# A two-layer decoder kernel: NF4 codes decoded in pairs on ScalarE and VectorE, and the last down product by seven blocks

## The chip, the cores and the metric

The kernel runs on one core of one Trainium2 chip. The metric is the device time of one execution in microseconds (us), as the median of three runs. A core has five engines that this text names: TensorE (PE, matrix products; its weight loads are shown as PEld), VectorE (DVE), ScalarE (ACT), GpSimd (POOL) and SyncE (SP, which here only issues DMAs). They run their own instruction streams in order and meet only at semaphores.

## The reference, cut to what matters

Six blocks run one after the other over 32 x 64 tokens of width 512, each with a residual sum and a LayerNorm behind it: attention with 32 heads of 16, cross-attention, a block-sparse feed-forward; then the same three kinds again. The change touches the sixth block, a gated feed-forward whose weights are 4-bit NF4 codes:

```python
def dequant_nf4(q, absmax, shape):
    w = NF4_CODE[q.reshape(-1)]
    w = w.reshape(-1, BLOCK) * absmax[:, None]
    return w.reshape(shape)
Wg = dequant_nf4(gate_q, gate_absmax, (M, HD))   # M = 1792, HD = 512
Wu = dequant_nf4(up_q, up_absmax, (M, HD))
Wd = dequant_nf4(down_q, down_absmax, (HD, M))
g = jnp.einsum('bsh,mh->bsm', x, Wg)
u = jnp.einsum('bsh,mh->bsm', x, Wu)
h = jax.nn.silu(g) * u
return jnp.einsum('bsm,hm->bsh', h, Wd)
```

Everything is in float32. A code is one of 16 values from -1 to 1.

## The kernel before, in words

**Order.** A planner (`Plan`) writes one list of steps. Every engine walks that same list and does its own share of each step, in order; semaphores with constant values join them. So what stands behind a waiting instruction on an engine is what the list puts there.

**Tiling.** The 2048 tokens are four groups of 512 (four tiles of 128). The last block (stage 5) has 7 sets of 256 inner columns; a task is one set for one group, so there are 28 tasks. A task has a step G1 and a step G2, and G1 of the next task stands ahead of G2 of this one:

- G1: PE makes four banks of gate and up products (pp, sc, pp, sc; each 4 products of 128x128 by 128x512). ACT takes the gate banks through Silu, DVE multiplies with the up banks into `hgate`.
- G2: PE makes four banks `ou` (one for each tile, 2 products each of 128x128 by 128x512); DVE adds each to the residual X (L1446).

Each of the four kinds of PSUM bank is a ring of two: PE may write bank n only when bank n-2 has been read.

**Dequantising.** A set needs three matrices of 128 x 1024 values (gate, up, down). For each, SP loads codes (int32, into SW) and scales (into AUX). DVE converts the codes to bf16 (L1228), starts the accumulator with one code (L1243), then for each of 14 more codes makes an equality mask (L1245) and adds mask times code to the accumulator (L1247); POOL multiplies by the scales (L927). These 16 pieces a matrix, 336 in all, are laid into the list by `place_dequantising`: 3 to each G1, 8 to each G2, and 96 already into the output steps D of stage 4 (second cross-attention, 4 sets by 4 groups), of which the last D has none. In stage 4 DVE and ACT also take turns in copying the projections out of PSUM (L1317 and L1318 on DVE).

**Blocks.** Stages 1 and 2 already make their second product by seven blocks: the four 256x256 quarters of each factor are combined into sums by POOL or DVE, and PE makes seven 256-wide products in place of eight. In stage 2 these are step F4, in parts of 2, 2, 2 and 1 banks (L1779).

Of the kernel before, what the change touches and what calls it, by code (L numbers as in the profile page):

```python
# [31 lines left out]
ALU = mybir.AluOpType  # L32
# [7 lines left out]
P = 128  # L40
# [17 lines left out]
                 0.44070982933044434, 0.5626170039176941, 0.7229568362236023, 1.0], np.float32)  # L58
FUTURE = -3.0e38
# [11 lines left out]
CODES_USED = [k for k in range(16) if CODE[k] != 0.0]  # L71
# [45 lines left out]
class Plan:  # L117
# [337 lines left out]
    def feed_forward_1(self, tasks):  # L455
        def g1(task):
            self.need(task)
            task.n = self.g1s
            self.g1s += 1
            task.g1 = self.add("G1", task=task)  # L460
            task.g1.gate = self.use("pp", ("act",), 2)
            task.g1.up = self.use("sc", ("dve",), 2)
            self.finish_norm()

        def g2(task):
            task.g2 = self.add("G2", task=task)
            task.g2.ou = self.use("ou", ("dve",), TILES)
            self.after(task)
            if task.last_group:
                self.finish_norm()  # L470

        g1(tasks[0])
        for i, task in enumerate(tasks):
            if i + 1 < len(tasks):
                g1(tasks[i + 1])
            g2(task)

    def place_dequantising(self):
# [7 lines left out]
        per_set = 3 * (len(CODES_USED) + 1)  # L486
        for i, s in enumerate(self.steps):
            limit = per_set if i < freed else 2 * per_set if i < self.steps.index(first) else FSETS * per_set
# [13 lines left out]
def decoder_kernel(nc, x_tok, x_T, ctx_T, pos, mask, hd_w, cross0_w, c1T, c2T, w1T, w2t, cross1_w,  # L502
# [9 lines left out]
    with ExitStack() as ctx:  # L512
# [25 lines left out]
        small = sb("small", [P, 152])  # L538
# [10 lines left out]
        masked = part(1)  # L549
        mx, sums, rinv = part(4, 8), part(4, 8), part(4, 8)  # L550
# [37 lines left out]
        hgate = OTf.rearrange("p (r c n) -> p r c n", r=2, c=2)  # L588
        dq = [AUX[:, 0:3072], W[:, 5120:8192], W[:, 0:3072]]
# [3 lines left out]
        dq_e = VBf[:, 512:1024].bitcast(BF16)  # L593
# [107 lines left out]
        s_dqe = sem("dq_equal")  # L701
        s_dqa = sem("dq_added")
        s_dqd = sem("dq_matrix_done")
        s_out = sem("out_stored")
# [21 lines left out]
        gate_tasks = [st.task for st in steps if st.kind == "G1"]  # L726
# [26 lines left out]

        per_matrix = len(CODES_USED) + 1

        @block.sync
        def _(sp):
# [31 lines left out]
            def load_codes(m):  # L789
                s, which = divmod(m, 3)  # L790
                if m:
                    sp.wait_ge(s_dqb, m)
# [47 lines left out]
            for st in steps:  # L840
# [38 lines left out]
                for p in range(*st.pieces):  # L879
# [3 lines left out]
                    if k == per_matrix - 1 and m + 1 < 3 * FSETS:  # L883
                        load_scales(m + 1)
# [11 lines left out]
        def _(pool):  # L896
# [3 lines left out]
            pool.wait_ge(s_init, 3)  # L900
# [17 lines left out]
            for st in steps:  # L918
                for p in range(*st.pieces):
                    m, k = divmod(p, per_matrix)  # L920
                    if k == per_matrix - 1:

                        s, which = divmod(m, 3)
                        acc = dq[s % 3][:, 1024 * which:1024 * which + 1024]
                        pool.wait_ge(s_dqe, (m + 1) * (2 * len(CODES_USED) - 1))
                        pool.wait_ge(s_dqs, 32 * (m + 1))
                        pool.tensor_tensor(acc, acc, dq_s, ALU.mult).then_inc(s_dqd, 1)  # L927

# [67 lines left out]
                if st.kind == "F3":  # L996
# [12 lines left out]
                    pool.tensor_tensor(t[:, 3, :], a12, t[:, 1, :], ALU.subtract).then_inc(s_hsum, 1)  # L1009
                if st.kind == "LS":  # L1010
# [6 lines left out]
        def _(act):  # L1017
# [31 lines left out]
            act.wait_ge(s_init, 3)  # L1049
            late = None  # L1050
            for st in steps:
# [131 lines left out]
                if st.kind == "G1":  # L1183
                    task = st.task
                    if task.n >= 2:
                        act.wait_ge(by_dve["sc"], gate_tasks[task.n - 2].g1.up[1].dve)
                    for c, u in enumerate(st.gate):
                        act.wait_ge(full["pp"], u.n + 1)
                        act.activation(silu[:, task.n % 2, c, :], bank("pp", u)[:, :],  # L1189
                                       ACT.Silu).then_inc(by_act["pp"], 1)  # L1190

        @block.vector
        def _(dve):
# [14 lines left out]
            dve.wait_ge(s_init, 3)  # L1208
            dve.tensor_copy(causal_b[:, :], causal[:, :]).then_inc(s_cb, 1)
            dve.tensor_copy(ident_h[:, :], ident[:, :]).then_inc(s_cb, 1)  # L1210
            chain = [0]
            other_half = [lane ^ 16 for lane in range(32)]

            def dequantise(p):

                m, k = divmod(p, per_matrix)
                s, which = divmod(m, 3)
                acc = dq[s % 3][:, 1024 * which:1024 * which + 1024]

                def link(ins):  # L1220
                    chain[0] += 1
                    ins.then_inc(s_dqe, 1)

                if chain[0]:
                    dve.wait_ge(s_dqe, chain[0])
                if k == 0:
                    dve.wait_ge(s_dqq, 16 * (m + 1))
                    dve.tensor_copy(dq_b, dq_q).then_inc(s_dqb, 1)  # L1228
                    return
                code = CODES_USED[k - 1]  # L1230
                if k == 1:
                    dve.wait_ge(s_dqb, m + 1)

                    if s >= 3:
                        if which < 2:
                            g1 = gate_tasks[GROUPS * (s - 2) - 1].g1
                            dve.wait_ge(full["pp"], g1.gate[1].n + 1)
                            dve.wait_ge(full["sc"], g1.up[1].n + 1)
                        else:
                            dve.wait_ge(full["ou"], gate_tasks[GROUPS * (s - 2) - 1].g2.ou[-1].n + 1)  # L1240
                    elif s:
                        dve.wait_ge(full["ou"], plan.set_done[n_sets - 3 + s])
                    link(dve.tensor_scalar(acc, dq_b, float(code), float(CODE[code]), ALU.is_equal, ALU.mult))  # L1243
                    return
                link(dve.tensor_scalar(dq_e, dq_b, float(code), None, ALU.is_equal))  # L1245
                dve.wait_ge(s_dqe, chain[0])
# [17 lines left out]
            for st in steps:  # L1264
# [170 lines left out]
                elif st.kind in ("D", "G2"):  # L1435
# [7 lines left out]
                    for i, u in enumerate(st.ou):  # L1443
# [4 lines left out]
                        if st.kind == "G2":  # L1448
                            pieces(st, i, i + 1 if i < 3 else 8)
                    if st.kind == "D":  # L1450
                        pieces(st, 0, 5)
                if st.kind == "LS":
# [10 lines left out]
                    if st.stage == 1:  # L1463
# [4 lines left out]
                        dve.wait_ge(s_held, 3 * (st.group + 1))  # L1468
                    for i in range(TILES):
# [41 lines left out]
                if st.kind == "G1":  # L1511
                    task = st.task
                    if task.n >= 2:
# [384 lines left out]
```

## Time and profile before

| | |
|---|---|
| runs | 3689.32, 3686.39, 3688.78 us; median 3688.78 |
| profiled execution, its time | 3690.2 us |
| its span, first to last instruction | 3688.4 us |
| granted TensorE clock, mean | 0.991 of full |
| PE busy | 3566.1 us (97%) |
| DVE busy | 2208.6 us (60%) |
| ACT busy | 904.4 us (25%) |
| POOL busy | 1055.7 us (29%) |

The time of a run holds 1.8 us more than the span. In the trace a float32 product shows as two instructions, so a bank of G1 is a row of x8, and rows of the timeline merge neighbours of one kind. The ends of matmuls are modelled; the distance from start to start is the better measure of what a piece of PE work takes.

### The profile page before, as it was taken

Reading aid. Unit: us, or ns where it says so; the run is one execution under the profiler, and the core shown is the slowest. Engines: PE = TensorE matmul, PEld = TensorE weight load, DVE = VectorE, ACT = ScalarE, POOL = GpSimd, SP = SyncE. Lnnn points to the kernel's source line nnn. Section 1 sums busy time; section 2 is a strip of 40 time slices with the busy share of each in tenths; the row PEclk is TensorE's granted clock in tenths of the full one; section 3 lists DMA queues with packets and bytes.
Section 4 is the critical chain, followed back from the end, with each engine's and each line's share of the span. In section 5 each row is a group of like instructions: output and inputs, shape, how many; then the busy total and the mean of one; then the engine's idle time right before and its main releaser. Section 6 shows DMA issues by size and latency. Waiting matters only on the chain. (4 is left out here: it accounts for less than half of the span.)

```text
span 3688.4 us, 42394 instructions
## 1 busy us (share of the span) xinstructions
PE 3566.1 (97%) x15852; PEld 2215.4 (60%) x15880; DVE 2208.6 (60%) x3665; ACT 904.4 (25%) x1822; POOL 1055.7 (29%) x1017
## 2 busy tenths in 40 slices
PE   7999999999999999999999799999999999999998
PEld 5665676676676677656666566566666654444443
DVE  6784444444444444456666877555553457999994
ACT  2443222222222222221111244323222222000000
POOL 4555443434434443312222445201111010000000
PEclk9999999999999999999999899999999999999999
DMA  4001000000000000100001000101000000111111
GB/s 182 30 1 40 1 29 1 29 1 29 29 1 29 1 29 4 35 12 12 24 12 41 22 13 1 45 6 33 12 28 1 6 12 12 35 34 35 34 29 46
DMA packets 83591, 89.98 MB, mean 24 GB/s; under 512 B 28320, under 2 KB 59424, under 8 KB 82752
## 3 DMA queue, kind: packets, MB, share of 16 engines
q1 hardware_dynamic: 83392, 87.28, 7.8%
q8 instruction: 131, 2.15, 0.2%
q14 instruction: 68, 0.56, 0.0%
HBM read 83.07 MB, written 4.19 MB: 24 GB/s over the span
## 5 line engine op out<-in xcount | busy, mean ns | idle before, releaser
L1544 PE MATMUL pp<-HT,W 128*128 128x512 f32 (+2 forms) x3904 | 1330.0, 493 | 28.9 <-DMA HT<-x_T 14.0
L1544 PEld LDWEIGHTS pp<-HT,W 128*128 128x128 f32 (+1 forms) x3904 | 632.5, 191 | 610.7 <-issue 597.1
L964 POOL TENSOR_TENSOR E<-E,small 128x512 f32<-128x512 f32 x256 | 264.6, 1055 | 1106.0 <-DVE small L1261 1106.0
L1544 PE MATMUL ou<-W,OT 128*128 128x512 f32 x896 | 405.3, 596 | 9.9 <-DVE X L1446 9.1
L936 POOL TENSOR_TENSOR SW<-SW,AUX 128x512 f32<-128x512 f32 x160 | 203.9, 1274 | 382.4 <-ACT SW L1041 382.3
L1544 PEld LDWEIGHTS ou<-W,OT 128*128 128x128 f32 x896 | 163.0, 190 | 205.3 <-issue 169.9
L1544 PEld LDWEIGHTS pp<-W,HT 128*128 128x128 f32 x2304 | 267.4, 192 | 17.2 <-issue 16.1
L1310 DVE TENSOR_TENSOR QT<-pp,AUX 128x512 f32<-128x512 f32 x128 | 88.1, 689 | 306.3 <-ACT SW L1041 306.3
L1544 PE MATMUL pp<-W,HT 128*128 128x128 f32 (+1 forms) x2304 | 269.8, 275 | 0.0
L1046 ACT ACTIVATE E<-E 128x512 f32<-128x512 f32 x256 | 160.3, 629 | 442.7 <-DVE E L1367 441.5
L1040 ACT ACTIVATE SW<-pp 64x512 f32<-64x512 f32 x160 | 95.2, 595 | 657.0 <-PE pp L1544 657.0
L1365 DVE TENSOR_REDUCE small<-sc 128x8 f32<-128x512 f32 (+1 forms) x256 | 176.0, 688 | 85.9 <-PE sc L1614 46.9
L1247 DVE SCALAR_TENSOR_TENSOR W<-VB,W 128x1024 f32<-128x1024 bf16 x168 | 205.9, 1225 | 5.8
L1367 DVE TENSOR_TENSOR E<-sc,small 128x512 f32<-128x512 f32 x256 | 177.1, 692 | 8.8
L1409 DVE TENSOR_TENSOR X<-X,ou 128x512 f32<-128x512 f32 x160 | 108.5, 678 | 121.6 <-PE ou L1698 121.6
L1446 DVE TENSOR_TENSOR X<-X,ou 128x512 f32<-128x512 f32 x208 | 140.2, 680 | 52.3 <-PE ou L1544 52.3
L1258 DVE TENSOR_REDUCE small<-E 128x8 f32<-128x512 f32 (+1 forms) x256 | 169.0, 660 | 3.2 <-ACT E L1046 3.2
L1123 ACT ACTIVATE PT<-tr 128x512 f32<-128x512 f32 x256 | 139.8, 594 | 126.8 <-PE tr L1643 125.9
L1189 ACT ACTIVATE PT<-pp 128x512 f32<-128x512 f32 x56 | 33.4, 597 | 538.6 <-PE pp L1544 538.6
L940 POOL TENSOR_TENSOR QT<-QT,SW 128x512 f32<-128x512 f32 x128 | 162.1, 1266 | 11.4 <-DVE QT L1310 1.5
L1247 DVE SCALAR_TENSOR_TENSOR AUX<-VB,AUX 128x1024 f32<-128x1024 bf16 x126 | 154.4, 1225 | 4.3
L1643 PE MATMUL tr<-ident,E 128*128 128x128 f32 x1024 | 140.2, 279 | 6.2 <-POOL E L964 6.0
(147 smaller groups left out, 4789.3 us busy)
## 6 DMA issues: line engine op xcount, KB each, us to landing
W<-cross_q SPq DMA_DIRECT2D x8, 1024.0 KB, 5.5
W<-cross_o SPq DMA_DIRECT2D x8, 1024.0 KB, 8.6
HT<-x_T SPq DMA_DIRECT2D x4, 1024.0 KB, 11.8
X<-x_tok SPq DMA_DIRECT2D x4, 1024.0 KB, 15.3
HT<-ctx_T SPq DMA_DIRECT2D x4, 1024.0 KB, 15.7
HT<-ctx_T SPq DMA_DIRECT2D x16, 256.0 KB, 4.9
out<-X SPq DMA_DIRECT2D x4, 1024.0 KB, 4.3
W<-w1T SPq DMA_DIRECT2D x7, 512.0 KB, 4.1
```

The costliest lines, as they stand in the source:

```text
L936: pool.tensor_tensor(sw3, sw3, sinv, ALU.mult).then_inc(s_swsin, 1)
L940: pool.tensor_tensor(dst, dst, sw3, ALU.add).then_inc(s_rope, 1)
L964: pool.tensor_tensor(e3, e3, rinv[:, n % 4, 0:blocks].unsqueeze(2).to_broadcast([P, blocks, 512 // blocks]), ALU.mult).then_inc(s_prob, 1)
L1046: act.activation(E[:, n % 4, :], E[:, n % 4, :], ACT.Exp, scale=SCALE[unit.task.kind]).then_inc(s_exp, 1)
L1123: act.activation(dst, src, ACT.Copy).then_inc(by_act["tr"], 1)
L1247: link(dve.scalar_tensor_tensor(out=acc, in0=dq_e, scalar=float(CODE[code]), in1=acc, op0=ALU.mult, op1=ALU.add))
L1258: dve.tensor_reduce(sums[:, n % 4, 0:blocks], blocked(E[:, n % 4, :], blocks), AX.X, ALU.add).then_inc(s_sum, 1)
L1365: dve.tensor_reduce(mx[:, n % 4, 0:blocks], blocked(ps[:, :], blocks), AX.X, ALU.max).then_inc(s_max, 1)
L1367: dve.tensor_tensor(blocked(e, blocks), blocked(ps[:, :], blocks), mx[:, n % 4, 0:blocks].unsqueeze(2).to_broadcast([P, blocks, 512 // blo ...
L1446: dve.tensor_tensor(X[:, tile, :], X[:, tile, :], bank("ou", u)[:, :], ALU.add).then_inc(by_dve["ou"], 1)
L1544: ins = pe.matmul(ps, lhsT, rhs, start=i == 0, stop=i == len(pairs) - 1)
L1643: ins = pe.transpose(ps[:, b * P:(b + 1) * P], E[:, n % 4, b * P:(b + 1) * P], ident[:, :])
```

## The change

- **Codes in pairs.** The 16 codes are 8 pairs (2k, 2k+1). ACT computes, for each pair, `odd * STEP[k] + CODE[2k]` over all 1024 elements (`odd` is the lowest bit of the code), with Identity, bias and scale; pair 0 goes straight into the accumulator, the others into one of three buffers in SUM. DVE makes a mask "code at least 2k" (L1335) and lets `copy_predicated` (L1338) overwrite the accumulator there. DVE extracts the lowest bits (`fetch_codes`, L1313) and multiplies with the scales (`scale_codes`, L1319); ACT converts the codes to bf16 (L1139). A matrix is now 8 pieces, 168 in all.
- **Placement.** G1 and G2 are cut into four parts each and interleaved. The pieces stand behind the bank reads of the parts of G2, 2, 2, 1 and 1 of them; none in G1. In stage 4 the D steps hold 1 and 2 pieces for each task, and 2 and 2 in the last set, 38 in all.
- **Down product by seven blocks.** G2 makes 7 banks of two 128x256 column halves each. POOL makes four sums of `hgate` for each task and four sums of the down matrix for each set. DVE reads 7 banks; two of them go to a held sum (`gate_held`), which three more adds bring into X before the last LayerNorm.
- **Small things.** 8 more memsets at the start; SP loads the scales of a matrix one piece order later; the LayerNorm steps stand at the end of a task's round.

```diff
-        per_set = 3 * (len(CODES_USED) + 1)
+        per_set = 3 * PAIRS
...
-                count = 3 if s.task.last_set else 2 if s.tiles[0] == 0 else 4
-            elif s.kind == "G1":
-                count = 3
+                count = 2 if s.task.last_set or s.tiles[0] else 1
             elif s.kind == "G2":
-                count = 8
+                count = (2, 2, 1, 1)[s.part]
...
-                        pool.tensor_tensor(acc, acc, dq_s, ALU.mult).then_inc(s_dqd, 1)
...
+            def pair_values(p):
...
+                if k == 0:
+                    act.wait_ge(s_odd, m + 1)
...
+                act.activation(dst, dq_odd, ACT.Identity, bias=even_code[:, k:k + 1],
+                               scale=float(STEP[k])).then_inc(s_pair, 1)
+                if k == 0:
+                    if m:
+                        act.wait_ge(s_pick, m * (PAIRS - 1))
+                    act.wait_ge(s_dqq, 16 * (m + 1))
+                    act.activation(dq_b, dq_q, ACT.Copy).then_inc(s_dqb, 1)
...
+            def fetch_codes(m):
...
+                dve.tensor_scalar(dq_odd, dq_q.bitcast(U16)[:, ::2], 1, None, ALU.bitwise_and).then_inc(s_odd, 1)
...
+                dve.tensor_tensor(accumulator(m), accumulator(m), dq_s, ALU.mult).then_inc(s_dqd, 1)
...
-                link(dve.tensor_scalar(dq_e, dq_b, float(code), None, ALU.is_equal))
-                dve.wait_ge(s_dqe, chain[0])
-                link(dve.scalar_tensor_tensor(out=acc, in0=dq_e, scalar=float(CODE[code]), in1=acc,
-                                              op0=ALU.mult, op1=ALU.add))
+                dve.tensor_scalar(dq_mask, dq_b, 2.0 * k, None, ALU.is_ge).then_inc(s_dqe, 1)
+                dve.wait_ge(s_dqe, n + 1)
+                dve.wait_ge(s_pair, m * PAIRS + k + 1)
+                dve.copy_predicated(accumulator(m), dq_mask, dq_pair[:, n % 3, :]).then_inc(s_pick, 1)
+                if k == PAIRS - 1 and m + 1 < 3 * FSETS:
+                    fetch_codes(m + 1)
...
-                    for i, u in enumerate(st.ou):
+                    pairs = ((h[:, 0, 0:256], w[:, 0, 0:256]), (s[:, 1, :], t[:, 1, :]),
+                             (h[:, 1, 0:256], w[:, 1, 0:256]), (s[:, 2, :], t[:, 2, :]),
+                             (s[:, 0, :], t[:, 0, :]), (h[:, 1, 256:512], t[:, 3, :]),
+                             (s[:, 3, :], w[:, 1, 256:512]))
+                    for k, u in enumerate(st.ou, 2 * st.part):
+                        a, b = pairs[k]
                         ps = take("ou", u)
-                        product(ps[:, :], [(hgate[:, task.n % 2, c, i * P:(i + 1) * P], w[:, c, :])
-                                           for c in range(2)]).then_inc(full["ou"], 1)
+                        if k == 1:
+                            pe.wait_ge(s_gsum, 4 * task.n + 4)
+                        fresh = k not in (2, 5, 6)
+                        for i in range(2):
+                            ins = pe.matmul(ps[:, i * 256:(i + 1) * 256], a[:, i * P:(i + 1) * P], b,
+                                            start=fresh and i == 0, stop=True, skip_group_check=True)
+                        ins.then_inc(full["ou"], 1)
```

On PE, in the middle of stage 5, one task's round before: four banks of the next task's gate (pp) and up (sc), then the four banks of the down product in one piece (x8 is counted here in products, 2 a bank).

```order
1443 L1544 MATMUL pp<-HT,W 128x512 x4
1444 L1544 MATMUL sc<-HT,W 128x512 x4
1445 L1544 MATMUL pp<-HT,W 128x512 x4
1446 L1544 MATMUL sc<-HT,W 128x512 x4
1447 L1544 MATMUL ou<-W,OT 128x512 x8
```

The same round now; VR and E hold the sums of `hgate` and of the down matrix.

```order
1621 L1662 MATMUL pp<-HT,W 128x512 x4
1622 L1928 MATMUL ou<-W,VR 128x256 x2
1623 L1662 MATMUL sc<-HT,W 128x512 x4
1624 L1928 MATMUL ou<-W,OT 128x256 x2
1625 L1928 MATMUL ou<-E,VR 128x256 x2
1626 L1662 MATMUL pp<-HT,W 128x512 x4
1627 L1928 MATMUL ou<-W,OT 128x256 x2
1628 L1928 MATMUL ou<-E,VR 128x256 x2
1629 L1662 MATMUL sc<-HT,W 128x512 x4
1630 L1928 MATMUL ou<-E,VR 128x256 x2
1631 L1928 MATMUL ou<-E,OT 128x256 x2
```

The one run of 8 down products became seven banks, of which never more than two stand together; between them stands one whole bank of gate or up.

On DVE, the down product's reads in the same region before (L1446 reads a bank, L1245 with L1247 is a piece):

```order
2668 L1446 TENSOR_TENSOR X<-X,ou 128x512
2669 L1245 TENSOR_SCALAR VB<-VB 128x1024
2670 L1247 SCALAR_TENSOR_TENSOR W<-VB,W 128x1024
2671 L1446 TENSOR_TENSOR X<-X,ou 128x512
2672 L1245 TENSOR_SCALAR VB<-VB 128x1024
2673 L1247 SCALAR_TENSOR_TENSOR W<-VB,W 128x1024
2674 L1446 TENSOR_TENSOR X<-X,ou 128x512
2675 L1245 TENSOR_SCALAR VB<-VB 128x1024
2676 L1247 SCALAR_TENSOR_TENSOR W<-VB,W 128x1024
2677 L1446 TENSOR_TENSOR X<-X,ou 128x512
```

And now (L1616 is the product of up and Silu, L1638 reads one or two banks, L1335 with L1338 is a lookup step, L1313 fetches the next matrix's low bits, L1319 scales the finished one):

```order
2431 L1616 TENSOR_TENSOR OT<-sc,PT 128x512
2432 L1638 TENSOR_TENSOR QT<-QT,ou 128x512 x2
2433 L1335 TENSOR_SCALAR VB<-VB 128x1024
2434 L1338 COPY_PREDICATED W<-VB,SUM 128x1024
2435 L1335 TENSOR_SCALAR VB<-VB 128x1024
2436 L1338 COPY_PREDICATED W<-VB,SUM 128x1024
2437 L1313 TENSOR_SCALAR SUM<-SW 128x1024
2438 L1638 TENSOR_TENSOR X<-X,ou 128x2x256 x2
2439 L1319 TENSOR_TENSOR W<-W,AUX 128x1024
2440 L1335 TENSOR_SCALAR VB<-VB 128x1024
2441 L1338 COPY_PREDICATED W<-VB,SUM 128x1024
2442 L1616 TENSOR_TENSOR OT<-sc,PT 128x512
```

Both banks of a part are read together, and the pieces stand behind them.

On ACT, in stage 4, the third task's second output step now holds two activations for one matrix's last pair and the next one's first, with the conversion behind them (L1109 is the exponential, L1215 the copy of the transposed probabilities PT that PE's next value product reads):

```order
951 L1109 ACTIVATE E<-E 128x512 x2
952 L1133 ACTIVATE SUM<-SUM,small 128x1024
953 L1133 ACTIVATE AUX<-SUM,small 128x1024
954 L1139 ACTIVATE VB<-SW 128x1024
955 L1215 ACTIVATE PT<-tr 128x512 x2
```

Before, the exponentials and the copy of PT stood next to each other there.

## Rows read from the trace of the kernel before

**Rows 1.** Page, part 1: busy time, share of the span, instructions.

```profile
PE 3566.1 (97%) x15852; PEld 2215.4 (60%) x15880; DVE 2208.6 (60%) x3665; ACT 904.4 (25%) x1822; POOL 1055.7 (29%) x1017
```

**Rows 2.** Windows: a stretch, then busy time by engine, clock, DMA.

```profile
3105.00:3570.00 465.00, 452.20 (x1043) 193.96 (x1044) 449.42 (x566) 28.15 (x48) 36.93 (x14) 1.00 0.12 33
```

**Rows 3.** Timeline, PE, one task's round: start, us, line, names, [idle before].

```profile
3206.46 3.60 PE L1544 MATMUL ou<-W,OT 128*128 128x512 f32 x8
3210.64 1.98 PE L1544 MATMUL ou<-W,OT 128*128 128x512 f32 x4 [0.59 <-DVE X L1446]
3212.84 1.98 PE L1544 MATMUL ou<-W,OT 128*128 128x512 f32 x4 [0.21 <-DVE X L1446]
3214.66 3.60 PE L1544 MATMUL pp<-HT,W 128*128 128x512 f32 x8
...
3228.39 1.88 PE L1544 MATMUL ou<-W,OT 128*128 128x512 f32 x4
```

**Rows 4.** Timeline, DVE, in that round.

```profile
3209.91 0.68 DVE L1446 TENSOR_TENSOR X<-X,ou 128x512 f32<-128x512 f32 x1
3210.51 0.42 DVE L1245 TENSOR_SCALAR VB<-VB 128x1024 bf16<-128x1024 bf16 x1
3210.96 1.22 DVE L1247 SCALAR_TENSOR_TENSOR W<-VB,W 128x1024 f32<-128x1024 bf16 x1
```

**Rows 5.** Waits of PE from 3065 to 3680: us in total, times, longest.

```profile
PE ou L1544 <- DVE X L1446: 12.8, 34, 0.7
```

**Rows 6.** Timeline, PE: stage 5's first bank, and its last two rounds.

```profile
3067.89 3.60 PE L1544 MATMUL pp<-HT,AUX 128*128 128x512 f32 x8
...
3639.24 7.07 PE L1544 MATMUL ou<-AUX,OT 128*128 128x512 f32 x16
...
3659.87 10.50 PE L1544 MATMUL ou<-AUX,OT 128*128 128x512 f32 x24
```

**Rows 7.** Timeline, PE, stage 2: two banks of F4, and what follows.

```profile
1704.52 1.07 PE L1779 MATMUL ou<-W,PT 128*128 128x256 f32 x4
1705.42 1.03 PE L1779 MATMUL ou<-W,SUM 128*128 128x256 f32 x4
1706.38 1.13 PE L1743 MATMUL sc<-E,AUX 16*128 16x256 f32 x8
```

**Rows 8.** Groups by form, DVE: count, then busy us and mean ns.

```profile
L1247 DVE SCALAR_TENSOR_TENSOR W<-VB,W 128x1024 f32<-128x1024 bf16 x168 | 205.9, 1225 | 5.8
...
L1245 DVE TENSOR_SCALAR VB<-VB 128x1024 bf16<-128x1024 bf16 x294 | 125.4, 427 | 5.8
...
L1362 DVE COPY_PREDICATED sc<-KR,small 128x512 f32<-128x512 uint16 x64 | 44.5, 695 | 132.1 <-PE sc L1625 132.0
...
L1204 DVE TENSOR_SCALAR W<-W 128x1024 f32<-128x1024 int32 x2 | 1.4, 694 | 5.8 <-DMA W<-pos 5.8
```

**Rows 9.** Groups by form, ACT: the exponentials, SBUF to SBUF.

```profile
L1046 ACT ACTIVATE E<-E 128x512 f32<-128x512 f32 x256 | 160.3, 629 | 442.7 <-DVE E L1367 441.5
```

**Rows 10.** Timeline, POOL and DVE, where POOL scales a matrix.

```profile
3198.63 2.85 POOL L927 TENSOR_TENSOR W<-W,AUX 128x1024 f32<-128x1024 f32 x1 [29.83 <-DVE W L1247]
3199.37 2.66 DVE L1243 TENSOR_SCALAR W<-VB 128x1024 f32<-128x1024 bf16 x1
```

**Rows 11.** One line's instructions, ns min/median/max: a block sum on POOL, stage 2.

```profile
L1007 POOL TENSOR_TENSOR SUM<-SUM,PT x28: 725/728/1054, 1628.9 to 2058.1; 128x256 f32<-128x256 f32 x28
```

**Rows 12.** Waits of PE from 2400 to 3068, in stage 4.

```profile
PE pp L1544 <- DVE QT L1318: 6.8, 3, 4.3
```

**Rows 13.** Timeline, stage 4: the PT copy on ACT, and PE's value product.

```profile
2730.61 1.09 ACT L1123 ACTIVATE PT<-tr 128x512 f32<-128x512 f32 x2
...
2734.22 1.89 PE L1677 MATMUL ou<-PT,VR 128*96 128x256 f32 x8
```

**Rows 14.** Timeline, DVE: statistics and normalising of the last group.

```profile
3677.43 2.47 DVE L1470 BATCH_NORM_STATS2 small<-X 128x6 f32<-128x512 f32 x4
...
3681.72 1.92 DVE L1480 TENSOR_SCALAR X<-X,small 128x512 f32<-128x512 f32 x4 [1.54 <-POOL small L1014]
```

More of the change, by code:

```diff
@@ L58, with exact_step @@
                  0.44070982933044434, 0.5626170039176941, 0.7229568362236023, 1.0], np.float32)
+def exact_step(low, high):
+    step = np.float32(np.float64(high) - np.float64(low))
+    for near in (step, np.nextafter(step, np.float32(9)), np.nextafter(step, np.float32(-9))):
+        if np.float32(low + near) == high:
+            return near
+    raise ValueError("no step leads from one code to the next")
+STEP = [exact_step(CODE[2 * k], CODE[2 * k + 1]) for k in range(8)]
 FUTURE = -3.0e38
@@ L70 @@
 STAGES = [(0, HD16, 1), (1, CROSS0, 8), (2, "ffn0", FSETS), (3, HD16, 1), (4, CROSS1, 4), (5, "ffn1", FSETS)]
-CODES_USED = [k for k in range(16) if CODE[k] != 0.0]
+PAIRS = 8
 class Use:
@@ L725, in decoder_kernel @@
         ffn_tasks = [st.task for st in steps if st.kind == "F1"]
-        gate_tasks = [st.task for st in steps if st.kind == "G1"]
+        gate_tasks = [st.task for st in steps if st.kind == "G1" and st.part == 0]
         cross0_first = next(t.n for t in cross_tasks if t.kind == CROSS0)
@@ L1182, in _ @@
                                        ACT.Copy).then_inc(by_act["tr"], 1)
-                if st.kind == "G1":
+                if st.kind == "G1" and st.part in (0, 2):
                     task = st.task
+                    u = task.gate[st.part // 2]
                     if task.n >= 2:
[L1186 to L1190, printed above, removed]
+                        act.wait_ge(by_dve["sc"], gate_tasks[task.n - 2].up[1].dve)
+                    act.wait_ge(full["pp"], u.n + 1)
+                    act.activation(silu[:, task.n % 2, st.part // 2, :], bank("pp", u)[:, :],
+                                   ACT.Silu).then_inc(by_act["pp"], 1)
+                if st.kind in ("D", "G2"):
+                    for p in range(*st.pieces):
+                        pair_values(p)
         @block.vector
@@ new lines, in _ @@
+                if st.kind == "G2":
+                    task = st.task
+                    at = task.group * TILES
+                    lower, upper = X[:, at:at + 2, :], X[:, at + 2:at + 4, :]
+                    held = gate_held[:, task.group]
+                    if st.part == 0:
+                        dve.wait_ge(by_dve["ou"], st.ou[0].dve - 1)
+                        if task.first:
+                            dve.wait_ge(s_xn, TILES * GROUPS * task.stage - TILES * (GROUPS - 1))
+                    parts = (held, held, lower[:, :, 0:256], upper[:, :, 256:512], upper[:, :, 256:512],
+                             upper[:, :, 0:256], lower[:, :, 256:512])
+                    for k, u in enumerate(st.ou, 2 * st.part):
+                        dst = parts[k]
+                        dve.wait_ge(full["ou"], u.n + 1)
+                        if k in (1, 4):
+                            dve.wait_ge(by_dve["ou"], u.dve - 1)
+                        src = blocked(bank("ou", u)[:, :], 2)
+                        if k == 0 and task.sub == 0:
+                            dve.tensor_copy(dst, src).then_inc(by_dve["ou"], 1)
+                        else:
+                            dve.tensor_tensor(dst, dst, src, ALU.add).then_inc(by_dve["ou"], 1)
+                    pieces(st, 0, 2)
@@ L1783, in _ @@
                     task = st.task
-                    if task.sub == 0:
+                    c, which = divmod(st.part, 2)
+                    if task.sub == 0 and st.part == 0:
                         turned(5, task.group)
-                    pe.wait_ge(s_dqd, 3 * task.sub + 2)
-                    mats = [dq[task.sub % 3][:, 1024 * m:1024 * m + 1024].rearrange("p (c n) -> p c n", c=KC)
-                            for m in range(2)]
-                    for c in range(2):
-                        for ring, u, w in (("pp", st.gate[c], mats[0]), ("sc", st.up[c], mats[1])):
-                            ps = take(ring, u)
-                            product(ps[:, :], [(w[:, k, c * P:(c + 1) * P], x_cols(5, k, task.group))
-                                               for k in range(KC)]).then_inc(full[ring], 1)
+                    pe.wait_ge(s_dqd, 3 * task.sub + which + 1)
@@ L1794, in _ @@
+                    w = dq[task.sub % 3][:, 1024 * which:1024 * which + 1024].rearrange("p (c n) -> p c n", c=KC)
+                    ring, u = (("pp", task.gate[c]), ("sc", task.up[c]))[which]
+                    ps = take(ring, u)
+                    product(ps[:, :], [(w[:, k, c * P:(c + 1) * P], x_cols(5, k, task.group))
+                                       for k in range(KC)]).then_inc(full[ring], 1)
                 if st.kind == "G2":
                     task = st.task
-                    pe.wait_ge(s_dqd, 3 * task.sub + 3)
```

210 lines of the change are left out of this document (139 added, 71 removed).

## The prediction

> **What bounds the kernel now.** I read the page's busy shares first: PE is busy in 97% of the span [rows 1], so a gain has to shorten PE's work or its waits. The table of windows then shows that stage 5 is special: in its middle 465 us VectorE is busy for 449 us [rows 2]. The timeline of one task's round there shows what the two do to each other. From one start of the down product to the next PE takes 21.93 us (3206.46 to 3228.39), and twice in it PE stands before a bank `ou` that DVE has not read [rows 3]. In the last rounds, where no decoding is left, the same round takes 20.63 us (3639.24 to 3659.87) [rows 6]. So a decoding round loses 1.30 us, and the waits, 34 at two a round, make 17 such rounds [rows 5]: 22.1 us. The list of waits says 12.8 us because the ends of matmuls are modelled; I go by starts. The cause is VectorE's load. A bank read keeps it 0.60 us (start to start) and a piece 0.45 + 1.22 = 1.67 us [rows 4]. Eleven pieces (at about 1.6, since two in 16 are short ones) and six reads or products are 17.6 + 3.6 = 21.2 us, more than PE's 20.63. Elsewhere stage 5 is pure PE time: 13.73 us of gate and up banks (3214.66 to 3228.39) and 6.90 us of down banks.
>
> **The change, part by part.**
>
> *Seven banks.* A bank of two 256-wide halves took 0.90 and 0.96 us from start to start in stage 2, the second of them with a change to another kind of product behind it [rows 7]. If the 256-wide products ran at half the time of the 512-wide ones it would be 3.43 / 4 = 0.86. I take 0.89 in the mean, 6.20 us for seven, against 6.90: 0.70 a task. PE's new round is 13.73 + 6.20 = 19.93 us. I sum to the end of the last gate and up bank (3659.87 before). Ahead of it lie the down products of 26 tasks now; after the change those 26 and four banks of the next: 26 x 6.20 + 3.6 = 164.8 for 26 x 6.90 = 179.4, **-14.6 us** (bounds: 0.86 gives -20, 0.96 gives -2).
>
> *VectorE.* A lookup step is a mask and a predicated copy. The masks before took 0.43 us with 16 bits in and out; the nearest row with a 32-bit side took 0.69 [rows 8]. Both sides are 16-bit now, so 0.43, with 0.69 as the other end. A predicated copy of 512 elements took 0.695; for 1024 the bounds are that and twice it, 1.39, and I take the 1.23 of the other 1024-wide operation that reads an accumulator [rows 8]. With the gap a step is 1.67 us as now (ends 1.15 to 2.1), but there are 7 a matrix instead of 14. Scaling comes to DVE (1.23) and so does the fetch of the low bits (0.69 to 1.23, I take 1.0). A round has 6 of 8 pieces: 5.25 x 1.67 + 0.75 x 2.2 = 10.4 us, and 7 bank reads and 2 products, 9 x 0.60 = 5.4. Together 15.8 us in a round of 19.93: VectorE is no longer the bound.
>
> Order decides too. At each reuse of a bank `ou` PE has other work between the bank's end and the write two banks later, at least two gate or up banks (6.9 us) and one of down. DVE's worst stretch there is two reads, two steps, a fetch and a scaling, 1.2 + 3.3 + 1.0 + 1.2 = 6.7 us, where 7.8 are to be had. So the 17 stalls go: **-22.1 us**. The margin is about 1 us at the fetch, over 2 us elsewhere.
>
> *ScalarE.* It gets 8 values and a conversion a matrix. A 512-wide activation took 0.63 [rows 9]; 1024 lies between that and 1.26, I take 1.06. That is 6.75 x 1.06 = 7.2 us a round beside two Silus, under half of it. Silu's place matters more: the first value of a matrix waits for DVE's fetch, and what stands behind it on ScalarE waits too. In stage 5 this meets PE once, where the last group's transposes before its first gate product stand behind such a pair and need their banks copied: about **+2 us**.
>
> *Stage 4.* PE lost 6.8 us in three waits for DVE's projection copies, one of them 4.3 [rows 12]. DVE's pieces per task fall from 6 of 1.6 us to 3 or 4 of about 2 us, so the two short waits go (2.5) and the long one halves (2.1): -4.6. But in the third task ScalarE's step is "last value, first value, convert" ahead of the PT copy. That copy started at 2730.61 in a like task, and PE wanted it at 2734.22 [rows 13]; behind a DVE step, a fetch and two activations (1.7 + 1.0 + 2.1, after two reads) it ends some 2.9 us too late. Net **-1.7 us** (+3 to -7).
>
> *POOL.* Four sums of 0.73 us a task [rows 11], 2.9 us and 2.9 more in a set's first task. It loses the scaling, 2.85 us a matrix [rows 10]. The sums start when the second product of `hgate` is there; PE wants them six banks (some 10 us) later. Hidden; without that cover 2.2 us a task. The eight memsets are hidden by the first load.
>
> *The end.* After the last up bank DVE has, in order: a product, two reads, a normalising (1.92 [rows 14]), a read, three held adds (2.0) and the statistics of the group before (2.9), which end 10.1 us in. Only then does it read the first two of the last seven banks; the rest follow at about DVE's pace, with one more normalising, to 17.9. Three held adds bring 20.0; from the statistics to the end of the span it was 11.0 us (3677.43 to 3688.4) [rows 14]. That is 31.0 where it was 28.5 (3659.87 to 3688.4): **+2.5 us**.
>
> **Sum:** -14.6 - 22.1 + 2 - 1.7 + 2.5 = -33.9. The profiled execution took 3690.2 us (span 3688.4 and 1.8 around it) and stands 1.4 over the median of the runs, so its successor is 3656.3 and a median 3654.9: I say 3655.
>
> **The rivals.**
>
> 1. *DVE still stalls PE in part.* POOL's work can hold DVE up: a DVE operation that starts inside POOL's scaling took 2.66 us and ended 0.55 after it, where a like one takes 0.69 [rows 8, 10]. POOL now runs four sums a task, three in a chain after a product, close to the reads and lookup steps. If all of it is lost, DVE's load is 15.8 + 2.9 = 18.7, still under 19.93, but the worst stretch passes the 7.8 us. With 0.5 us in 22 rounds it costs 11 us: 3666; with 1 us 3677. Waits of a lookup step for ScalarE's conversion do the same. For it: rows 10, and a margin of 1 us. Against: the margin is that narrow only at the fetch, once in eight pieces. Chance 0.22. The Trainium skill ("SBUF — State Buffer", section "SBUF: two separate sides") says that the port pair that GpSimd and VectorE share is an exclusive lock, held for a whole instruction, which speaks against moving the scaling to one engine while giving the other small sums; rows 10 agree with it.
>
> 2. *The lookup step is dear, and the kernel is slower.* The place is L1335 with L1338. VectorE binds again once a step costs 1.67 + (19.93 - 15.8) / 5.25 = 2.46 us, and the 34 us are eaten at another 34 / 22 / 5.25 = 0.3: from 2.76 us on the kernel is slower. A mask at the pace of the 1024-wide two-input operation (1.23 [rows 8]) with the upper 1.39 for the copy is 2.66 us with its gap, which gives about 3678; only a predicated copy at over 1.5 us goes past it. Against: the predicated copy in stage 1 ran no slower than other 512-wide ones (0.695) [rows 8]. Chance 0.06. In "VectorE: DVE Perf Modes" (section "The perf-mode tier table") the Trainium skill gives tensor_scalar its fastest mode on 16-bit data in SBUF; no row of this case has bf16 in and uint16 out.
>
> 3. *Seven 256-wide banks cost what eight did* (weight loads that don't hide), 0.99 us a bank: +17 us, 3672. Rows 7 speak against it. Chance 0.04.
>
> 4. *Better than forecast:* the waits of stage 4 go and ScalarE's two late places are covered: 3655 - 7 = 3648. Chance 0.10.
>
> **How the numbers follow.** The forecast itself has 0.58, with 3650 to 3661 as its own range from the bounds of bank, end and stage 4. Rival 4 takes the low end to 3645, rival 1 most of the high end: 3678 leaves out rival 2, a part of rival 1 and what I have not thought of. No change that can be told here is 0.2%, 7.4 us: 3681 to 3696. Beyond that are rival 2 and a little of the unforeseen: slower 0.06, same 0.04, faster 0.90.
>
> **What would show it.** In the changed profile: down banks at 0.86 to 0.90 us from start to start; rounds of stage 5 of 19.9 us with no wait of PE for DVE's bank reads; L1335 at 0.43 and L1338 at 1.23 us; ACT's 1024-wide values at 1.06; DVE under 85% busy in the middle of stage 5; one wait of PE for PT of about 3 us in stage 4; the end 31 us after the last up bank. I am wrong if waits "PE ou <- DVE" remain in most rounds, if L1338 is over 1.5 us, or if PE waits for the sums of `hgate`.

## The result, and the profile after

| | before | after |
|---|---|---|
| median of the runs | 3688.54 us (3686.39 to 3689.32) | 3654.44 us (3653.65 to 3655.17) |
| ratio | | 0.9908 [0.9891, 0.9926] |
| profiled execution, its span | 3690.2, 3688.4 us | 3654.93, 3653.0 us |

The kernel is 34.1 us faster; 33.9 were forecast. (The median of before is over four runs here, 3688.54; over the first three it was 3688.78.) The page's busy shares [rows 1] now read:

```profile
PE 3536.3 (97%) x16188; PEld 2285.3 (63%) x16216; DVE 2048.3 (56%) x3467; ACT 1099.5 (30%) x2011; POOL 1112.2 (30%) x1144
```

PE does 30 us less work at the same share of a shorter span. The window in the middle of stage 5 [rows 2]:

```profile
3105.00:3540.00 435.00, 432.90 (x1323) 249.83 (x1322) 354.90 (x448) 173.94 (x188) 86.41 (x105) 1.00 0.13 36
```

VectorE went from 97% to 82% of it, ScalarE from 6% to 40%, and PE is at 99.5%. One round on PE [rows 3], in the timeline:

```profile
3246.53 3.60 PE L1662 MATMUL pp<-HT,W 128*128 128x512 f32 x8
...
3255.99 3.60 PE L1662 MATMUL pp<-HT,W 128*128 128x512 f32 x8
3259.42 1.03 PE L1928 MATMUL ou<-W,OT 128*128 128x256 f32 x4
3260.28 1.03 PE L1928 MATMUL ou<-E,VR 128*128 128x256 f32 x4
...
3264.58 1.03 PE L1928 MATMUL ou<-E,VR 128*128 128x256 f32 x4
...
3266.31 3.60 PE L1662 MATMUL pp<-HT,W 128*128 128x512 f32 x8
```

It takes 19.78 us, with no wait in it. Less 13.73 for the gate and up banks that leaves 6.05 for seven down banks, 0.865 us each from start to start (3259.42 to 3260.28 is one). Of the 34 waits for X [rows 5] one is left, at the end. All of PE's waits from 3060 to the end, by what they were for:

```profile
PE ou L1928 <- DVE QT L1638: 4.2, 1, 4.2
PE tr L1830 <- ACT HT L1259: 1.7, 2, 1.4
PE ou L1928 <- DVE X L1638: 1.6, 1, 1.6
PE pp L1662 <- ACT HT L1259: 1.4, 2, 0.7
```

The first and third lie behind the last up bank. The new operations, first as one line's instructions (ns, least/median/most), then as groups by form (busy us, mean ns) [rows 8, 9]:

```profile
L1335 DVE TENSOR_SCALAR VB<-VB x147: 412/426/798, 2422.1 to 3520.8; 128x1024 uint16<-128x1024 bf16 x147
L1338 DVE COPY_PREDICATED W<-VB,SUM x84: 1300/1312/1716, 2944.8 to 3442.2; 128x1024 f32<-128x1024 uint16 x84
```

```profile
L1133 ACT ACTIVATE SUM<-SUM,small 128x1024 f32<-128x1024 uint16 x147 | 159.7, 1137 | 0.0
...
L1313 DVE TENSOR_SCALAR SUM<-SW 128x1024 uint16<-128x1024 uint16 x21 | 14.2, 677 | 0.0
```

Where the span's 35.4 us went, by three marks on PE. Stage 5 begins at 3067.84 (before 3067.89 [rows 6]), and stage 4 began within 0.1 us of before: nothing from stage 4. From there to the end of the last up bank it was 591.98 us and is 552.72 (3620.56): -39.3. From there to the end of the span it was 28.5 and is 32.4: +3.9.

Stage 4 has two waits behind ScalarE that weigh. The timeline at the first, and at the last group's:

```profile
2514.91 1.15 ACT L1133 ACTIVATE AUX<-SUM,small 128x1024 f32<-128x1024 uint16 x1 [3.46 <-DVE SUM L1313]
...
2516.91 1.06 ACT L1215 ACTIVATE PT<-tr 128x512 f32<-128x512 f32 x2
...
2518.03 3.37 PE L1795 MATMUL ou<-PT,VR 128*96 128x256 f32 x8 [2.05 <-ACT PT L1215]
2521.19 1.35 PE L1662 MATMUL pp<-HT,W 128*128 128x512 f32 x2
...
3041.07 2.17 ACT L1133 ACTIVATE SUM<-SUM,small 128x1024 f32<-128x1024 uint16 x2
3043.15 1.06 ACT L1215 ACTIVATE PT<-tr 128x512 f32<-128x512 f32 x2
...
3043.77 3.52 PE L1830 MATMUL tr<-ident,X 128*128 128x128 f32 x16 [2.90 <-ACT PT L1215]
```

In the first, ScalarE stands 3.46 us before the fetch, then does a value and the conversion, and only then copies PT. Behind the wait the value product takes 3.16 us from start to start, where the same eight matmuls otherwise take 1.73 (their modelled length is 1.89 [rows 13]). At the second place the transposes to the next value product take 3.31 us (3043.77 to 3047.08), where the kernel before took 2.33 behind a wait of 1.16.

The end, PE and then DVE:

```profile
3620.56 1.03 PE L1928 MATMUL ou<-E,VR 128*128 128x256 f32 x4
...
3626.07 1.13 PE L1928 MATMUL ou<-E,VR 128*128 128x256 f32 x4 [1.64 <-DVE X L1638]
3631.45 2.05 PE L1928 MATMUL ou<-AUX,OT 128*128 128x256 f32 x4 [4.25 <-DVE QT L1638]
3633.28 2.54 PE L1928 MATMUL ou<-E,VR 128*128 128x256 f32 x8
```

```profile
3626.05 1.90 DVE L1565 TENSOR_TENSOR X<-X,QT 128x512 f32<-128x512 f32 x3
3627.98 2.48 DVE L1568 BATCH_NORM_STATS2 small<-X 128x6 f32<-128x512 f32 x4
...
3630.64 1.45 DVE L1638 TENSOR_TENSOR QT<-QT,ou 128x512 f32<-128x512 f32 x2
3633.53 0.69 DVE L1638 TENSOR_TENSOR X<-X,ou 128x512 f32<-128x512 f32 x1 [1.44 <-PE ou L1928]
```

DVE does held adds and statistics while PE waits 4.25 us, as forecast; then the bank takes 1.83 us (3631.45 to 3633.28) instead of 0.87, and DVE in its turn waits for PE.

### The profile page after: what moved, and what is told of

It is laid out like the page before. It is cut to its first block, busy times and chain, and to the rows that moved or that the text cites. A ratio compares the mean times of both kernels' runs of the same rounds, so it can differ in the third digit from the quotient of the medians.

```text
span 3653.0 us, 43694 instructions
## 1 busy us (share of the span) xinstructions
PE 3536.3 (97%) x16188; PEld 2285.3 (63%) x16216; DVE 2048.3 (56%) x3467; ACT 1099.5 (30%) x2011; POOL 1112.2 (30%) x1144
## 4 chain that ended last, share of the span: by engine, by line
PE 90%; DVE 6%; issue 2%; ACT 1%; POOL 1%; DMA 0%; SPq 0%; DVEq 0%; POOLq 0%; another core or an unknown queue 0%; ACTq 0%
PE pp L1662 43%; PE ou L1816 11%; PE ou L1662 6%; PE sc L1662 5%; PE ou L1897 5%; PE ou L1928 5%; PE sc L1743 3%; PE tr L1761 3%; PE ou L1778 2%; PE ou L1795 1%; PE sc L1750 1%; PE sc L1732 1%; DVE small L1459 1%; PE sc L1861 1%; PE tr L1830 1%
## 5 line engine op out<-in xcount | busy, mean ns | idle before, releaser
L1662 PE MATMUL ou<-W,OT 128*128 128x512 f32 x640 | 285.4, 593 | 0.9 <-ACT OT L1248 0.6
L1109 ACT ACTIVATE E<-E 128x512 f32<-128x512 f32 x256 | 160.2, 629 | 404.1 <-DVE E L1461 402.8
L1662 PEld LDWEIGHTS ou<-W,OT 128*128 128x128 f32 x640 | 116.7, 190 | 125.3 <-issue 124.2
L1503 DVE TENSOR_TENSOR X<-X,ou 128x512 f32<-128x512 f32 x160 | 108.5, 678 | 121.7 <-PE ou L1816 121.7
L1215 ACT ACTIVATE PT<-tr 128x512 f32<-128x512 f32 x256 | 139.6, 593 | 119.1 <-PE tr L1761 119.1
L1133 ACT ACTIVATE SUM<-SUM,small 128x1024 f32<-128x1024 uint16 x147 | 159.7, 1137 | 0.0
L1761 PEld LDWEIGHTS tr<-ident,E 128*128 128x128 f32 x1024 | 115.5, 142 | 47.5 <-issue 46.2
L1248 ACT ACTIVATE OT<-ou 128x512 f32<-128x512 f32 (+2 forms) x256 | 125.0, 515 | 62.6 <-PE ou L1788 43.9
L1638 DVE TENSOR_TENSOR X<-X,ou 128x512 f32<-128x512 f32 x140 | 93.5, 685 | 72.7 <-PE ou L1928 70.7
```

Source lines behind the costliest of these rows:

```text
L1109: act.activation(E[:, n % 4, :], E[:, n % 4, :], ACT.Exp, scale=SCALE[unit.task.kind]).then_inc(s_exp, 1)
L1662: ins = pe.matmul(ps, lhsT, rhs, start=i == 0, stop=i == len(pairs) - 1)
L1761: ins = pe.transpose(ps[:, b * P:(b + 1) * P], E[:, n % 4, b * P:(b + 1) * P], ident[:, :])
```

## The experiments

Theory A, that of the prediction: VectorE's load and the order on it made the stalls, and the new decoding alone takes them away. Theory B: the stalls go because of the shape of the change (steps cut in four, banks interleaved), and the decoding matters little.

**The pair decoding alone.** G1 and G2 stand whole again, the down product has eight 512-wide products, no sums on POOL.

```diff
-            for part in range(3):
-                if following:
-                    g1(following, part + 1)
-                g2(task, part)
+            if i + 1 < len(tasks):
+                for part in range(4):
+                    g1(tasks[i + 1], part)
+                self.finish_norm()
+            for part in range(4):
+                g2(task, part)
...
-                count = (2, 2, 1, 1)[s.part]
+                count = (1, 1, 1, 3)[s.part]
```

> The changed kernel with the down product by eight again (four banks, no sums, no held part) and with G1 and G2 uncut, in the order of the kernel before: 4 gate and up banks, then 4 down banks in one run, the six pieces behind the four reads as 1, 1, 1 and 3. So of the change only the pair decoding is left. Theory A (VectorE's load made the stalls): the load falls from 21.2 us a round to 10.6 + 6 x 0.6 = 14.2, under PE's 20.6, so the 22 us of stalls go: 3666 to 3670 us, with at most one stall of 1 to 2 us every fourth round where the fetch and the scaling stand between two reads. Theory B (the alternation of reads and pieces inside one run of banks makes them, whatever the load): rounds stay at 21.9 us while there are pieces, 3688.

Measured: 3685.14 us (3680.95 to 3688.39), ratio 0.999 [0.998, 0.9999]. Theory A had promised 3666 to 3670 us, so by its time this is B. By its trace it is not: PE waits for X once in all of stage 5. PE's waits for ScalarE and for X in stage 5, a window, and two places on PE:

```profile
PE tr L1777 <- ACT HT L1222: 12.5, 2, 7.4
PE ou L1609 <- DVE X L1584: 0.8, 1, 0.8
```

```profile
3130.00:3150.00 20.00, 11.88 (x32) 6.14 (x31) 11.40 (x15) 6.44 (x8) 0.00 (x0) 0.74 0.21 54
```

```profile
3108.02 1.97 PE L1777 MATMUL tr<-ident,X 128*128 128x128 f32 x8 [5.06 <-ACT HT L1222]
3110.68 6.22 PE L1609 MATMUL pp<-HT,AUX 128*128 128x512 f32 x8 [0.69 <-ACT HT L1222]
...
3142.36 1.97 PE L1777 MATMUL tr<-ident,X 128*128 128x128 f32 x8 [7.43 <-ACT HT L1222]
```

PE waits twice for ScalarE's copies of the transposes to HT, which stand behind a first value, a conversion and more values. The gate bank behind the first wait takes 6.22 us, not 3.60.

**Decoding and cutting.** The pair decoding with the steps cut in four and interleaved as in the change, pieces 2, 2, 1 and 1, but still eight products: one down bank of two 512-wide products in each part, no sums on POOL.

```diff
-                s.ou = self.use("ou", ("dve",), 1 if part == 3 else 2)
+                s.ou = self.use("ou", ("dve",), 1)
```

> As the run before, but with G1 and G2 cut and interleaved as in the changed kernel, one down bank of eight products in each part, pieces 2, 2, 1, 1. Only the seven blocks are missing. Rounds of 13.73 + 6.87 = 20.6 us without stalls. Against the changed kernel: 26 x 0.81 + 0.8 x 4 less, so PE takes some 19 to 22 us more, and the end is 3 to 4 us shorter: 3654.4 + 16 = 3670. Theory A gives the same time as for the decoding alone, within 3 us; theory B gives at least 15 us between the two.

Measured: 3667.79 us (3666.39 to 3671.57), ratio 0.9944 [0.993, 0.9959]. That is 13.4 us over the changed kernel, which has only the seven banks more: the worth of the seven banks, with what they cost at the end. The 17 us between this kernel and the first could still be B's.

**ScalarE's copies first.** The kernel of the pair decoding alone, with one edit on ScalarE: in the first two tasks of stage 5 its values stand behind the copies of the transposes to HT.

```diff
                 if st.kind in ("D", "G2"):
-                    for p in range(*st.pieces):
-                        pair_values(p)
+                    if st.kind == "G2" and st.task.n in (0, 1) and st.part >= 2:
+                        kept += range(*st.pieces)
+                    else:
+                        for p in range(*st.pieces):
+                            pair_values(p)
+                if st.kind == "LNT" and kept:
+                    for p in kept:
+                        pair_values(p)
+                    kept = []
```

> The first experiment's kernel (pair decoding alone, 3685.1 us) with one edit: in the first two tasks of stage 5 ScalarE's values of the third and fourth part stand behind its copies of the transposes that follow, not ahead of them. Theory: the first kernel's missing 17 us, against the interleaved one's 3667.8, are those two waits of PE for ScalarE's copies (5.1 and 7.4 us, 12.5 in all) and the matmuls at half clock behind them. Then this kernel gives 3666 to 3671 and the granted clock of 3105 to 3150 is near 1.00. Rival: cutting and interleaving the steps is worth something in every round. Then only the 12.5 us or less come back, and the time is 3673 to 3680. If the waits are not the matter at all it stays at 3685.

Measured: 3665.51 us (3663.83 to 3668.56), ratio 0.9937 [0.992, 0.9954]. The same window, and PE at the first place:

```profile
3130.00:3150.00 20.00, 20.00 (x47) 8.69 (x47) 13.39 (x19) 10.19 (x11) 0.00 (x0) 1.00 0.20 53
```

```profile
3101.06 1.15 PE L1785 MATMUL tr<-ident,X 128*128 128x128 f32 x8 [0.25 <-ACT HT L1223]
```

The 19.6 us that came back are 12.0 of waits (12.5 to 0.5) and, at the first place, 3.3 more: from the transposes to the up bank it was 8.71 us (3108.02 to 3116.73) and is 5.37; two such places make 18.7. So the stalls for X go with the decoding alone, 24 us in all (3689.5 to 3665.5), and cutting and interleaving are worth nothing with eight products (3667.8 against 3665.5, the ranges overlap). They helped only while ScalarE's order stood as it was: with them PE's waits for HT are 1.7 us and not 12.5. Nothing is left for theory B here; the next kernel tests its other side.

**The old decoding with the new shape.** Equality masks and accumulations, 12 of the old pieces a round, scaling on POOL, seven banks, cut as after.

```diff
-                count = (2, 2, 1, 1)[s.part]
+                count = (4, 4, 2, 2)[s.part]
```

> The changed kernel (seven blocks, cut and interleaved parts) with the old decoding: equality mask, multiply and add, 16 pieces a matrix, scaling on GpSimd; 12 pieces a round (4, 4, 2, 2), since the block sums of the down matrix want a set finished before its first task. Theory A: VectorE has 12 x 1.6 + 9 x 0.6 = 24.6 us of work in each of 22 rounds where PE has 19.8, so PE stalls 4.8 us a round, 106 us: about 3760, slower than the kernel before. Theory B: the interleaved order hides the pieces, 3655 to 3670.

Measured: 3783.12 us (3782.21 to 3784.0), ratio 1.0255 [1.024, 1.0271]: slower than before. Waits of PE, and the window 3105 to 3500:

```profile
PE ou L1908 <- DVE X L1618: 87.4, 39, 3.5
```

```profile
3105.00:3500.00 395.00, 332.70 (x925) 181.83 (x924) 383.87 (x480) 20.70 (x35) 109.51 (x92) 0.94 0.11 32
```

VectorE at 97% binds: its load is 12 x 1.6 + 9 x 0.6 = 24.6 us in a round of 19.8. Over 22 rounds the load alone gives 106 us on top of 3654.4, 3760, as theory A had it; the other 23 us came with a granted clock of 0.94. Theory B, 3655 to 3670, is out, and with the old decoding seven banks in this shape are slower than eight were.

**The same pieces in one place.** The changed kernel, with six pieces behind the first pair of bank reads and none behind the others: VectorE's load is unchanged. ScalarE's values move with the pieces.

```diff
-                count = (2, 2, 1, 1)[s.part]
+                count = (6, 0, 0, 0)[s.part]
```

> The changed kernel with the same work, but the six pieces of a round all behind the first pair of bank reads (6, 0, 0, 0). Load alone (theory A in its pure form: 16 to 17 us of VectorE in a round of 19.8) gives no change, 3654. If the place counts as well: six lookup steps are 10.4 us, with fetch and scaling 12.3, and PE wants the bank of the third product 8.6 us after the second's end, so VectorE's read comes 3 to 5 us late in each of 22 rounds: 3720 to 3760.

Measured: 3795.66 us (3792.61 to 3797.03), ratio 1.0291 [1.0273, 1.0308], the dearest kernel of all and above the 3720 to 3760 expected, with VectorE at 60% in the middle. Waits of PE, the window, one wait in PE's timeline, and the read it is for on DVE:

```profile
PE ou L1928 <- DVE X L1638: 93.6, 23, 5.1
```

```profile
3105.00:3500.00 395.00, 332.95 (x916) 190.43 (x913) 238.13 (x310) 127.03 (x138) 52.56 (x73) 0.89 0.11 30
```

```profile
3336.67 3.60 PE L1662 MATMUL sc<-HT,W 128*128 128x512 f32 x8
3345.32 2.05 PE L1928 MATMUL ou<-E,VR 128*128 128x256 f32 x4 [5.06 <-DVE X L1638]
...
3352.74 1.03 PE L1928 MATMUL ou<-W,VR 128*128 128x256 f32 x4
...
3344.51 1.27 DVE L1638 TENSOR_TENSOR X<-X,ou 128x512 f32<-128x512 f32 x2
```

The read comes behind 12.2 us of decoding (3332.31 to 3344.51), 1.7 of them waits for ScalarE. From the end of the second bank (3331.51) to the write that wants this read PE has only 8.6 us of other work. Of the 141 us over the changed kernel 92 are the waits (93.6 less the 1.6 that it has itself). The three banks behind one take 7.42 us (3345.32 to 3352.74) instead of 5.16: 2.3 us at each of 23 waits is 52, about the other 49, and that is what the expectation lacked. A load above PE's round says that a stall must come; a load below it doesn't say that none does. There the longest stretch decides.

**Statistics later, at the end.** The second-last group's held adds and statistics move behind the first part of the last G2.

```diff
-            if part == 3:
+            if part == 3 and task is not tasks[-2]:
                 self.after(task)
...
+                if task is tasks[-1] and part == 0:
+                    self.after(tasks[-2])
```

> The changed kernel, with the held adds and the statistics of the last but one task (group 2) placed behind the reads of the first two down banks of the last task instead of ahead of them. VectorE's work is the same. After the last up bank the changed kernel takes 32.4 us; its PE waits 1.6 and 4.2 us for bank reads there, and VectorE in turn 1.44 + 0.78 + 0.17 + 0.36 us for banks. If the end is one chain of VectorE's work with these waits in it, they go and the time falls by 2.5 to 3 us: 3651.5. If VectorE's total alone sets it, no change.

Measured: 3653.48 us (3650.03 to 3658.6), against 3654.44. In the profiled execution the end is 32.6 us (3623.90 to 3656.5), as before the edit. The 4.25 us wait stands two banks later, the slow banks behind it too:

```profile
3636.70 2.04 PE L1930 MATMUL ou<-E,VR 128*128 128x256 f32 x4 [4.25 <-DVE X L1640]
3638.53 1.91 PE L1930 MATMUL ou<-E,OT 128*128 128x256 f32 x4
```

My theory that their place makes the end long fell: whichever bank stands behind them pays.

**Values ahead of the fetch, in stage 4.** ScalarE computes the values of the second output step already in the first; those that need a fetch which isn't there yet stand behind the PT copy.

```diff
+                if st.kind == "D" and st.tiles == [0, 1]:
+                    ahead = next(s.pieces for s in steps if s.kind == "D" and s.task is st.task and s.tiles == [2, 3])
+                    stop = next((p for p in range(ahead[0] + 1, ahead[1]) if p % per_matrix == 0), ahead[1])
+                    for p in range(st.pieces[0], stop):
+                        pair_values(p)
+                    kept = range(stop, ahead[1])
+                if st.kind == "T" and kept:
+                    if st.unit.first:
+                        for p in kept:
+                            pair_values(p)
+                        kept = ()
```

> The changed kernel, with ScalarE's values for the second output step of each stage 4 task computed in the first output step already, and a first value that would have to wait for a fetch kept until behind the copy of PT. VectorE's instructions are unchanged. Theory: the waits of PE for PT (2.05 us at 2518, 0.62 at 2998, 2.90 at 3044 where 1.16 stood before the change) come from these activations standing ahead of the copy. They go, but for about 1.2 at the last: 3654.4 - 4.3 = 3650. Rival: the copy is late because VectorE is late, and ScalarE only seems to be the cause: no change, or the wait turns up at the projection copies.

Measured: 3646.55 us (3644.88 to 3648.44), ratio 0.9884 [0.9867, 0.99]. PE near the start of stage 4, then ScalarE and PE at the two places:

```profile
2397.70 7.28 PE L1674 MATMUL pp<-W,HT 128*128 128x96 f32 x64
...
2510.20 1.09 ACT L1216 ACTIVATE PT<-tr 128x512 f32<-128x512 f32 x2 [1.78 <-PE tr L1773]
...
2513.81 1.89 PE L1807 MATMUL ou<-PT,VR 128*96 128x256 f32 x8
2515.54 7.03 PE L1674 MATMUL pp<-HT,W 128*128 128x512 f32 x16
...
3035.72 1.14 PE L1842 MATMUL tr<-ident,X 128*128 128x128 f32 x8 [0.83 <-ACT PT L1216]
...
3058.59 3.60 PE L1674 MATMUL pp<-HT,AUX 128*128 128x512 f32 x8
```

Stage 5 begins at 3058.59 in place of 3067.84, 9.2 us earlier. But the bank at 2397.70, ahead of every moved instruction, stood at 2399.50 in the changed kernel's profiled execution, so 1.8 of it are not the edit's, and 7.4 are; the medians differ by 7.9. At the first place the wait of 2.05 went and the product takes 1.73 us (2513.81 to 2515.54) in place of 3.16: 3.5 us. At the second the wait shrank by 2.07 and the transposes to the next value product take 2.33 in place of 3.31. That is 6.5 of the 7.4. I had expected 4.3, the waits alone.

**Both edits**, the last two diffs in one kernel.

> Both changes of place together. They act at different ends of the program, so the gains add: 3654.4 - 2.8 - 4.3 = 3647.3.

Measured: 3645.46 us (3645.18 to 3646.43), ratio 0.9881 [0.9866, 0.9895]. It beats the kernel before by 44 us and the changed one by 9, and can't be told from the edit on ScalarE alone.

## Why the prediction was right, and where it missed

- **The bound and the 17 stalls (-22.1), with +2 for a value that comes late.** Right. Between the two marks 39.3 us went; 26 x 6.053 + 3.46 = 160.8 for 179.4 are the banks, 18.6, so the rest is 20.7, where 22.1 - 2 = 20.1 was forecast. PE's wait for the late value is there too, 1.7 us where 0.5 stood in the kernel before. Decoding alone, once ScalarE's order is mended, gives 24 us; the old decoding in the new shape gives none of it.
- **The margin at the banks `ou`.** The conclusion held, the reason given for it did not. The prediction says that between a bank's end and the write two banks later PE has at least two gate or up banks and one of down, 7.8 us. Between the end of the third down bank and the start of the fifth (3260.28 to 3264.58) stand one down bank and one up bank, 4.3 us. What makes it enough is that DVE reads both banks of a part ahead of its pieces, so the pieces have to fit between the end of a part's second bank and the write that waits for the next part's first: 3255.99 to 3264.58, 8.6 us. With six pieces in that stretch the stall came, 5.1 us.
- **The bank (-14.6).** The mis-sized term: 0.865 us and not 0.89, the 256-wide products at half the time of the 512-wide ones. The gain is 18.6, inside the bounds (by the same sum 0.96 gives 0.8 and 0.86 gives 19.4, not 2 and 20); the row with a change of product behind it in stage 2 [rows 7] was a poor guide.
- **VectorE's costs.** Mask 0.426 us (0.43 forecast), predicated copy 1.31 (1.23, bounds 0.695 to 1.39): just under twice the 512-wide one. The fetch took 0.68, below my range of 0.69 to 1.23, and left the margin of the worst stretch wider than I had it.
- **ScalarE.** 1.137 us for a value (1.06), within bounds.
- **Stage 4 (-1.7).** This step failed: it gave nothing. The gain on projection copies came, and more than the 4.6 forecast: the 6.8 us of waits [rows 12] became one of 1.8, and the slow bank behind the longest (5.21 us from start to start for 3.43) went with it, some 7 us. The loss behind ScalarE was the mis-sized term, 6.4 us for 2.9. I had counted "last value, first value, convert" ahead of one PT copy. The wait there was 2.05 us, but two plain values stand ahead of the last group's PT copy too, 2.90 us where 1.16 stood before, and behind both waits PE ran slowly for a while, which I had priced at nothing. With ScalarE's order mended the stage gives 7.4 us.
- **The end (+2.5).** 32.4 us, where I said 31.0. Up to the first late read it went as forecast (10.1 us in, 3630.64). From there I worked it out at DVE's pace; behind the 4.25 us wait the banks ran at 1.83 us, and DVE stood 1.44 + 0.78 + 0.17 + 0.36 us before them.
- **Rival 1** has its mechanism in the trace, and PE lost nothing by it. POOL's sum and VectorE's copy at one time (least times 0.72 and 1.30 us):

```profile
3149.88 1.76 POOL L1050 TENSOR_TENSOR E<-W 128x256 f32<-128x256 f32 x1
...
3149.37 1.72 DVE L1338 COPY_PREDICATED W<-VB,SUM 128x1024 f32<-128x1024 uint16 x1
```

  Both are longer where they meet, and the sum ends 0.55 us behind the copy. The Trainium skill ("SBUF — State Buffer", section "SBUF: two separate sides") has the two engines' port pair as an exclusive lock; these rows agree. The predicated copy's mean is 1.37 and its least 1.30, the mask's 0.47 and 0.41: some 0.7 us a round, where more than 3 are free.
- **Rivals 2 and 3** were out by their own rows: a step of 1.78 us and not 2.76, a bank of 0.865 and not 0.99. Rival 4's 3648 became possible only with another order on ScalarE.

The medians differ by 34.1 us and the profiled spans by 35.4, since the profiled execution of before lay 1.7 over its median and that of after 0.5. That the total came out within 1 us is in part luck, misses that cancelled: in the span -4.0 (bank) and -0.6 (stalls) against +1.65 (stage 4) and +1.4 (end). One slip ahead of the prediction: the kernel before had 73 and not 96 of its pieces in stage 4, 263 being left for 24 rounds. No term used the number.

## What to carry to other kernels

Moving work to an idle engine is not free where that engine also copies for the critical one: list what stands behind each added instruction, for each of its places, and put what must wait for a third engine behind the copies. Compare load with the round first, then the longest stretch between two reads with what PE has to do in the meantime; the second decides even at 60% load. Price a wait of several microseconds at more than its length.

## What the runs showed of the hardware

- **The clock after a wait.** Behind waits of PE of 5.06 and 7.43 us (decoding alone), 4.25 us (the end) and 2.05 and 2.90 us (stage 4) the next matmuls take up to twice their time: a bank of gate products 6.22 us for 3.60, a down bank 1.83 us for 0.87. The granted clock is 0.55 from 3108.0 to 3116.7 in the kernel with decoding alone and 0.57 from 2518 to 2521 in the changed one, near half, which is 1.2 in place of 2.4 GHz; a few microseconds later it is 1.00 again (3116.8 to 3125.0). It cost 3.3 us at one place, some 50 us over a whole kernel with 23 waits. The kernel before had one such place itself. The length alone does not decide: in the kernel with early values a wait of 2.67 us was followed by matmuls at full speed (granted clock 1.00). What tells the two apart stays open. The kernel before, then the one with early values:

```profile
3006.89 5.37 PE L1544 MATMUL pp<-HT,W 128*96 128x512 f32 x8 [4.25 <-DVE QT L1318]
...
2999.34 3.67 PE L1674 MATMUL pp<-HT,W 128*96 128x512 f32 x8 [2.67 <-DVE QT L1424]
```

- A 1024-wide predicated copy with a 16-bit mask takes 1.31 us; taking the low bit out of every second 16-bit word, 0.68 us.
